# A third queue for q's stacked rows, with changed places for the gate load, the last maxima and the last tile's orders

### What is the reference?

```python
def fp4(x):                       # blocks of 16 along the last dim
    scale = max(max(abs(xb), -1) / 6, 1e-12)
    return GRID[searchsorted(MID, abs(xb / scale))] * sign(xb) * scale
q = layernorm(x) @ Wq + bq;  k = ctx @ Wk + bk;  v = ctx @ Wv + bv
attn = softmax(q_h @ k_h.T / sqrt(32))            # 16 heads
x = x + tanh(g_xattn) * (concat(attn @ v_h) @ Wo + bo)
n = layernorm(x)
h = silu(fp4(n) @ fp4(w_gate).T) * (fp4(n) @ fp4(w_up).T)
return x + tanh(g_ffn) * (fp4(h) @ fp4(w_down).T)
```

### What does the change do?

GpSimd issues the third band of q's stack in every chunk, in place of SyncE, with its own pair of semaphores, and waits for them are added on TensorE and ScalarE. The second half of the spread weights is made after GpSimd's first such copies. The load of `w_gate` is issued by ScalarE before the first normalisation, not behind it. The second chunk's normalisation moves from VectorE to ScalarE, between its second and third q output. The two last weight maxima cross the partitions in bank 7 between the score maxima, not in bank 6 ahead of them. The last chunk's score maxima rotate over four banks up to the eighth group, and over two from there. A residual load is issued after the transposes of the first tiles. In the last tile ScalarE takes its first silu between the previous tile's high parts.

```diff
-        STACK = 16 * (3 * G + 1)
+        STACK, THIRD = 16 * (2 * G + 1), 16 * G
         def max_bank(i, n):
-            return bank[2 + n % (2 if i == last else 4)]
+            return bank[2 + n % (2 if i == last and n >= 8 else 4)]
 # sync
                         stack_rows(i + 1, 0, qh)
                         if i >= 1:
                             store(i - 1, 0)
-                        stack_rows(i + 1, 2, qh)
-                        if i >= 1:
                             store(i - 1, 1)
...
-                    residual(i, 1)
                     if i >= last - 1:
                         tiles.transposed(sp, 0, i - last + 1, i - last + 1)
+                    residual(i, 1)
...
                 stack_rows(0, 0, qh)
-                stack_rows(0, 2, qh)
 # gpsimd
-                spread_weights(1)
+                def stack_third(i):
+                    pool.wait_ge(s["qh_ok"], KT * (i + 1))
+                    if i == 1:
+                        pool.wait_ge(s["wsplit_l"], 3)
+                    for gg in range(G):
+                        g.dma_start(qs[i % 2][2 * DK:3 * DK, gg:H:G, :], qh[DK * gg:DK * gg + DK, :, :]
+                                    ).then_inc(qs_third[i % 2], 16)
...
                     q_low(i + 1, 3)
+                    stack_third(i + 1)
...
                 q_low(0, 3)
+                stack_third(0)
+                spread_weights(1)
 # tensor: max_scores
-                    if i == last and n >= 2:
+                    if i == last and n >= 10:
                         pe.wait_ge(s["m_red"], TC * HG * i + n - 1)
 # tensor: spread_sums
-                        if i == 0:
-                            pe.wait_ge(s["mx_rd"], 4)
-                        if i == 2:
-                            pe.wait_ge(s["mx_rd"], 5)
+                    if hg == 1 and i in (0, 2):
+                        pe.wait_ge(s["mx_rd"], 4 + i // 2)
 # tensor: body
-                        if i in (1, 3):
-                            pe.wait_ge(s["of_ok"], HG * i)
-                            maxima_across(4 + i // 2, bank[6], w_max[:, i // 2:i // 2 + 1])
                     pe.wait_ge(qs_dma[i % 2], STACK * (i // 2 + 1))
+                    pe.wait_ge(qs_third[i % 2], THIRD * (i // 2 + 1))
                     for n in range(TC * HG):
                         if i in (1, 3) and n == 2:
-                            maxima_everywhere(4 + i // 2, bank[6], 1)
+                            pe.wait_ge(s["rd_ok"], i)
+                            maxima_across(4 + i // 2, bank[7], w_max[:, i // 2:i // 2 + 1])
+                        if i in (1, 3) and n == 4:
+                            maxima_everywhere(4 + i // 2, bank[7], 1)
                         max_scores(i, n)
 # scalar: setup
                 a.copy(kh, kf).then_inc(s["k_h"], 1)
+                act.dma_start(gu_raw[:, 0, :, :], w_gate.rearrange("(t p) n -> p t n", p=P)).then_inc(ld_raw[0], 16)
...
                 wq_high(wq_halves[1])
-                act.dma_start(gu_raw[:, 0, :, :], w_gate.rearrange("(t p) n -> p t n", p=P)).then_inc(ld_raw[0], 16)
 # scalar: q_out
                         act.wait_ge(qs_dma[(i - 1) % 2], STACK * ((i - 1) // 2 + 1))
+                        act.wait_ge(qs_third[(i - 1) % 2], THIRD * ((i - 1) // 2 + 1))
 # scalar: before the chunks
                 for mt in range(KT):
                     q_out(0, mt)
+                    if mt == 1:
+                        normalised(1)
 # vector: body, chunks 1 and 3; the setup loses normalise(1)
-                    if i in (1, 3):
-                        maxima_diagonal(4 + i // 2, bank[6], 1)
                     for n in range(TC * HG):
                         maximum(i, n)
+                        if i in (1, 3) and n == 1:
+                            maxima_diagonal(4 + i // 2, bank[7], 1)
                         if i in (1, 3) and n == 4:
-                            maxima_read(4 + i // 2, bank[6], w_all[:, i // 2:i // 2 + 1])
+                            maxima_read(4 + i // 2, bank[7], w_all[:, i // 2:i // 2 + 1])
 # scalar: feed-forward tiles
+            if i == last:
+                h_high(*prev(j, p), i - 1, 0)
+                act.wait_ge(s["h_ok"], count(*prev(j, p), NC, NC))
+                silu(act, j, p, i, 0)
+                h_high(*prev(j, p), i - 1, 1)
+                h_high(*prev(j, p), i - 1, 2)
+                h_abs(j, p, i, 0)
+                silu(act, j, p, i, 1)
+                h_abs(j, p, i, 1)
+                silu(act, j, p, i, 2)
+                h_abs(j, p, i, 2)
+                return
```

More of the change, by code:

```diff
@@ L183, in gated_block @@
         qs_dma = [sem(f"qs_dma{p}") for p in range(2)]
+        qs_third = [sem(f"qs_third{p}") for p in range(2)]
         x1_out = [sem(f"x1_out{n}") for n in range(2)]
@@ L923, in _, with normalised @@
                 a.copy(kh, kf).then_inc(s["k_h"], 1)
+                act.dma_start(gu_raw[:, 0, :, :], w_gate.rearrange("(t p) n -> p t n", p=P)).then_inc(ld_raw[0], 16)
                 def wq_high(c):
                     a.activation(wqh[:, :, c], wq_raw[:, :, c], ACT.Copy, scale=cwq).then_inc(s["wsplit_h"], 1)
[L928 to L931, removed]
+                def normalised(i):
+                    act.wait_ge(s["shift_ok"], i + 1)
+                    if i == 1:
+                        act.wait_ge(s["xt_ps"], KT)
+                    for t in range(TC):
+                        a.activation(xc[:, t, :], (x_next if i == 1 else xc)[:, t, :], ACT.Identity, bias=shift[:, t:t + 1],
+                                     scale=rstd[:, t:t + 1]).then_inc(s["xn_ok"], 1)
+                normalised(0)
                 act.wait_ge(s["fac_ok"], 2)
@@ L1134, in normalise @@
                     dve.wait_ge(s["shift_ok"], i + 1)
-                    if i == 1:
-                        dve.wait_ge(s["xt_ps"], KT)
                     for t in range(TC):
-                        d.tensor_scalar(xc[:, t, :], (x_next if i == 1 else xc)[:, t, :], rstd[:, t:t + 1], shift[:, t:t + 1],
+                        d.tensor_scalar(xc[:, t, :], xc[:, t, :], rstd[:, t:t + 1], shift[:, t:t + 1],
                                         ALU.mult, ALU.add).then_inc(s["xn_ok"], 1)
@@ L1387, in _ @@
                 wq_low(2, wq_halves[1])
-                normalise(1)
                 dve.wait_ge(s["ld_v"], 32)
@@ L1882, in body @@
             silu(act, j, p, i, 0)
-            if i < last:
-                tiles.magnitude(act, *nxt(j, p), i + 1)
+            tiles.magnitude(act, *nxt(j, p), i + 1)
             h_abs(j, p, i, 0)
             silu(act, j, p, i, 1)
-            if i < last:
-                tiles.high(act, *nxt(j, p), i + 1)
+            tiles.high(act, *nxt(j, p), i + 1)
             h_abs(j, p, i, 1)
```

### What did one profiled run look like?

One profiled execution on the slowest core, in us unless ns is written; L12 is line 12 of the kernel. 1 busy time (PEld: TensorE's weight loads), 2 busy tenths in 40 slices (PEclk: granted clock), 3 DMA queues, 4 the chain that ended last, 5 costly groups with the idle time before them and its releaser, 6 DMA issues.

```text
span 1069.2 us, 18548 instructions
## 1 busy us (share of the span) xinstructions
PE 1035.2 (97%) x6416; PEld 517.2 (48%) x6416; DVE 919.9 (86%) x1962; ACT 452.2 (42%) x750; POOL 538.7 (50%) x587
## 2 busy tenths in 40 slices
PE   6899999999998999999999999999999999999997
PEld 4455545555454444444444444444444444444443
DVE  6789999898886689998999899989998999899973
ACT  4554665666664533333333333333333333333331
POOL 7365486696674244445435443544354435443532
PEclk9899999999998999999999999999999999999999
DMA  8947776877785734334233423342324232423232
GB/s 264 281 119 248 184 195 156 207 193 181 196 202 144 222 81 94 96 76 93 70 92 77 93 68 94 76 94 70 92 77 92 68 94 76 93 70 92 68 83 57
DMA packets 229404, 131.77 MB, mean 123 GB/s; under 512 B 179037, under 2 KB 196201, under 8 KB 229098
## 3 DMA queue, kind: packets, MB, share of 16 engines
q1 hardware_dynamic: 225106, 124.56, 46.1%
q10 hardware_dynamic: 4248, 6.56, 1.9%
HBM read 57.42 MB, written 19.66 MB: 72 GB/s over the span
## 4 chain that ended last, share of the span: by engine, by line
PE 82%; DVE 7%; POOL 3%; DMA 3%; ACT 2%; issue 1%; SPq 1%; ACTq 0%; DVEq 0%; POOLq 0%
PE bank L1767 42%; PE bank L1813 21%; PE bank L754 5%; PE bank L670 4%; PE bank L782 2%; PE bank L703 2%; PE bank L788 2%; PE bank L768 1%; POOL ohl L473 1%; DVE xc L1138 1%; PE bank L648 1%; DVE nm L1151 1%; DMA xc<-in_x_dram 1%; DVE w_unit L1218 1%; POOL ql L469 1%
## 5 line engine op out<-in xcount | busy, mean ns | idle before, releaser
L1767 PE MATMUL bank<-gate_up,qf 128*128 128x512 f16 (+1 forms) x2304 | 466.3, 363 | 0.9 <-DMA qf<-xhl 0.9
L1767 PEld LDWEIGHTS bank<-gate_up,qf 128*128 128x128 f16 x2304 | 225.2, 98 | 233.0 <-issue 2.9
L1813 PE MATMUL bank<-down_w,h_across 128*128 128x512 f16 x1056 | 234.6, 381 | 3.8 <-DMA h_across<-h_parts 3.0
L1813 PEld LDWEIGHTS bank<-down_w,h_across 128*128 128x128 f16 x1056 | 103.6, 98 | 126.7 <-issue 5.4
L1725 POOL TENSOR_TENSOR h<-h,hsn 128x512 f32<-128x512 f32 (+1 forms) x96 | 93.2, 985 | 141.4 <-DVE hsn L1955 141.4
L1866 ACT ACTIVATE bank<-h 128x512 f32<-128x512 f32 (+1 forms) x96 | 54.3, 566 | 233.0 <-DVE h L1925 229.1
L1733 POOL TENSOR_TENSOR h_parts<-h,h_parts 128x512 f16<-128x512 f32 (+1 forms) x96 | 101.8, 1074 | 0.0
L1857 ACT CAST h_parts<-h 128x512 f16<-128x512 f32 (+1 forms) x96 | 55.9, 583 | 102.0 <-POOL h L1725 102.0
L1151 DVE TENSOR_REDUCE nm<-bank 128x4 f32<-128x512 f32 x128 | 82.8, 685 | 14.8 <-PE bank L703 14.5
L1548 POOL TENSOR_TENSOR xc<-xc,xs 128x512 f32<-128x512 f32 x32 | 33.9, 1059 | 109.9 <-DVE xc L1543 109.9
L1905 DVE TENSOR_TENSOR h<-sg,bank 128x512 f32<-128x512 f32 (+1 forms) x96 | 61.1, 636 | 29.5 <-ACT sg L1846 29.4
(11 more groups left out here) (205 smaller groups left out, 1591.8 us busy)
## 6 DMA issues: line engine op xcount, KB each, us to landing
qs<-qh SPq DMA_DIRECT2D x64, 128.0 KB
xr<-in_x_dram SPq DMA_DIRECT2D x16, 512.0 KB, 4.5
x_after_attention<-xr SPq DMA_DIRECT2D x32, 256.0 KB, 2.9
xc<-x_after_attention SPq DMA_DIRECT2D x32, 256.0 KB, 3.0
yr<-x_after_attention SPq DMA_DIRECT2D x32, 256.0 KB, 3.0
out_dram<-yr SPq DMA_DIRECT2D x32, 256.0 KB, 2.0
xc<-in_x_dram SPq DMA_DIRECT2D x6, 1024.0 KB, 5.2
qs<-ql SPq DMA_DIRECT2D x28, 128.0 KB
```

The source lines that it names most:

```text
L1767: m = nc.tensor.matmul(bank[banks_of(i, c)[half]][:, 0:WIDE[c]], xt[:, a, :], w[:, kt, col:col + WIDE[c]], start=k == 0, stop=k == 3 * KT - 1)
L1813: m = mm(out_bank(i)[:], across(ft, h, i), w[:, ft, :], start=ft == 0 and n == 0, stop=ft == FT - 1 and n == 2)
```

### How fast was the old version?

| what | number |
|---|---|
| time, median of 3 runs | 1067.47 us (1066.61 to 1070.19) |
| the profiled execution: its own time, its span | 1071.03 us, 1069.2 us |
| TensorE busy | 1035.2 us, 97% of the span |
| VectorE, ScalarE, GpSimd busy | 919.9, 452.2, 538.7 us |
| TensorE busy in 25 to 56 us | 26.23 of 31 us, DMA share 0.90 |
| TensorE busy in 205 to 245 us; GpSimd | 39.80 of 40 us; 30.09 us |
| TensorE busy in 420 to 1010 us | 590.00 of 590 us |
| TensorE busy from 1050 us to the end | 12.93 of 19.2 us |
| first normalisation (chunk 0) on ScalarE, 4 instructions from 16.66 us | 2.93 us |
| the chain at the end: 72 first products of the last tile | from 1028.24 us, 14.26 us |
| the chain at the end: TensorE waits for the DMA that transposes h | from 1053.91 us, 3.08 us |

### What was expected?

TensorE was taken to bound the kernel, working 1035.2 us of the 1069.2 us span, so only its idle time could be won. Sum: 1067.5 - 3.5 (start) - 1.5 (maxima) - 2.7 (last tile) + 1.5 (cost) = 1061.3 us, range 1057 to 1066.5.

### Did it help?

Slower: a run takes 0.79% more time than it did.

The changed kernel took 1076.62 us (median of 6 runs, 1074.74 to 1079.67) against 1068.17 us before (6 runs, 1066.61 to 1070.19): a ratio of 1.0079, 95% interval 1.0060 to 1.0098. It is slower, by some 8.4 us. Its profiled execution took 1076.15 us with a span of 1074.3 us, 5.1 us above the span before; that execution of the kernel before, at 1071.03 us, was longer than any of the six.

What follows compares the result with a forecast made beforehand.

Steps and rivals of the forecast that it cites:

- The cost of the issues: Other chunks: four issues per chunk take time on GpSimd, busy about three quarters, and win nothing there; adds 1.5 us.
- The strongest rival: Seven chunks: GpSimd issues cost over 1 us, weight units come 1.5 us late each; 1070.3 us; chance of slower 0.08.
- The start: Before the first scores: earlier third band and gate load win most of TensorE's 3.13 us wait; 3.5 us counted in all.
- ScalarE takes the normalisation: Start, second chunk: 2.93 us on ScalarE instead of 4.40 us on VectorE, last two q outputs some 2 us later.
- The maxima: TensorE's 1.4 us waits for the last weight maximum and for score maxima shrink; wins about 1.5 us.
- The last tile: End of kernel: earlier first silu moves the chain to the last transposes up about 2.7 us, inside TensorE's 3.08 us wait.

### Why was the prediction wrong?

The forecast was 1061.3 us and faster; the kernel took 1076.6 us and is slower than the 1068.2 us before. The main cause is that the four copies that GpSimd now issues in every chunk stand in its order directly ahead of the weight units, 2.27 us in which it computes nothing, and that this reaches TensorE. Moving only the issue behind the units brought the time to 1067.5 us (ratio to before 0.9985, 0.9968 to 1.0002; 1.0079 with the issue ahead of them), with the same copies on the same queue. Putting 2.0 us of idle arithmetic on GpSimd at that place in the old kernel, without any copy, made it 0.58% slower (1075.6 us).

- **The cost of the issues was put at 1.5 us for all chunks.** This step failed. I took GpSimd's busy share, about three quarters, as room for 2 us. But the share says nothing of what waits behind the instruction: the weight units follow at once, ScalarE waits for them, VectorE for ScalarE, and the residual update that frees TensorE's output bank stands behind VectorE's rounding. VectorE's waits for the units grew from 2.2 to 14.8 us, TensorE got 7.7 us of new waits in five chunks, and the chunks became 5.8 us longer even though other parts of the change made them shorter (with the issue moved behind the units they were 3.5 us shorter than before the change, of which an estimated 1.7 us is TensorE's clock, at half for longer in the trace before: 0.51 on the mean of 333 to 340 us).
- **The strongest rival was this mechanism, tied to a wrong price.** It asked for issues of over 1 us each and gave 1070.3 us. The issues measured 0.57 us, less than the 0.64 us of SyncE, and the loss came all the same. The condition should have been where they stand, not what one costs.
- **The start was to win 3.5 us; it lost 2.4 us.** That TensorE stood 3.13 us for q's stack in flight was right; that the issuing set its landing, SyncE's eight copies and the low rows behind the gate load, was not. In seven traces, with two queues or three, gate load early or late, the scores start 14.2 to 14.9 us after q's first copy is issued, and the DMA engines are saturated (share 1.01 from 38 to 52 us in the kernel before). Only with the 3.8 MB of x and w_up held back until q's stack had landed did this fall, to 9.3 us. The Trainium skill states in "DMA: Bandwidth & Descriptors", section "Issuing engines are not separate DMA queues", that DMAs from all engines run on the same 16 DMA engines, and that issuing from several at once saves only the time of issuing. The traces agree: the last of the twelve copies was issued 6.8 us after the start of the first before and 5.1 us after the change, yet the scores came 14.4 and 14.5 us after it. The Trainium skill's page "Perfetto Trace Analysis", section "DMA Optimizations", says that balancing over the issuing engines may help where descriptor generation is the limit and not DMA time; the share of 1.01 shows the other case.
- **ScalarE takes the normalisation in 2.93 us instead of 4.40 us.** It took 2.94 us. But q's first copy went out 1.2 us later (35.81 against 34.61 us), or 1.7 us later counted from the end of that chunk's statistics on GpSimd (5.0 against 3.3 us; the four traces with this normalisation on ScalarE all have 5.0). The forecast had these 2 us, and counted a gain all the same. Since the landing follows q and not the transposes, the delay was what counted and the saving only lengthened TensorE's wait, from 3.1 to 7.3 us. With that normalisation back on VectorE the scores started at 49.16 us and the kernel took 1073.4 us. The long wait was followed by more: TensorE was granted half its clock from 46 to 56 us (0.83 on the mean of those 10 us before), and the score products ran at that level. So the first scores are 1.3 us late and the second chunk's work 2.4 us.
- **The maxima were to win 1.5 us.** The direction held, and the waits shrank by more: that for the last weight maximum, 1.4 us, is gone, and that for score maxima fell by 0.8 us. No run has this part alone.
- **The last tile was to win 2.7 us.** The direction was right, the size in part. The first silu moved up by 2.7 us against TensorE's products, as forecast, but the last transposes by only 1.55 us: two small VectorE operations took 1.52 us instead of 0.42 us, which is the difference. TensorE's wait fell from 3.0 to 1.4 us. The stretch as a whole won 3.1 us, but 1.5 us of that are the last 33 products, which took 7.3 us instead of 8.8 us, at a higher granted clock; with the third queue alone, whose last tile is in the old order, they took 7.3 us as well, and 9.0 us in the kernel with the added arithmetic, in the old order too, so this part is not shown to be owed to the order.

What stays open: how much of the start is lost for good in a typical execution. In two traces, with the third queue alone and with the gate load at its old place, a further stretch from 70 to 77 us ran at a granted clock of 0.51 and 0.55, an estimated 3 us more (7 x 0.49 and 7 x 0.45), and in the others it did not.

### What carries over to other kernels?

Before an instruction, a DMA issue too, is put on an engine that is not the bottleneck, look at the instruction that it pushes back and at who waits for that one; the busy share of the engine doesn't answer this. With the four copies issued ahead of the weight units the kernel took 1076.6 us, and behind them 1067.5 us. Here another queue did not shorten the wait for a transfer, because the issuing was not the limit: look at the DMA share first, and if it is near 1, at which loads could come later. Holding 3.8 MB of loads back brought the first scores 4.4 us forward, but the wait stood in ScalarE's order and cost TensorE 4.7 us there; a place where it holds up nothing was not tried.

### What did the runs show of the hardware?

The two small VectorE operations of the last tile were stretched while GpSimd was at work on the tile before. The timeline before, with GpSimd idle from 1037.71 us:

```profile
1038.47 0.24 DVE L1918 TENSOR_SCALAR hs<-ham,w_powers 128x32 f32<-128x32 f32 x1
...
1039.13 0.18 DVE L1923 TENSOR_SCALAR hrc<-hrc 128x32 f32<-128x32 f32 x1
```

After, with GpSimd's subtractions running beside them:

```profile
1043.90 2.02 POOL L1746 TENSOR_TENSOR h_parts<-h,h_parts 128x512 f16<-128x512 f32 x2
...
1044.02 1.07 DVE L1941 TENSOR_SCALAR hs<-ham,w_powers 128x32 f32<-128x32 f32 x1
...
1045.51 0.45 DVE L1946 TENSOR_SCALAR hrc<-hrc 128x32 f32<-128x32 f32 x1
```

They took 1.07 and 0.45 us, not 0.24 and 0.18 us. The rest of the trace after shows that this is no accident. From 420 us on, the first of them stands 91 times: 57 times with no GpSimd instruction beside it, always at 0.24 us, and 34 times with one, at 0.36 to 0.56 us and once at 1.07 us. In 33 of the 34 it ended 0.03 to 0.05 us after the GpSimd instruction; in the last tile GpSimd's two instructions are one row, and their boundary is not seen. The reciprocal between the two took 0.35 us in both kernels. That GpSimd's work is what holds this operation up is thus likely, but no run varies it.

A wait of TensorE can cost more than itself. The stretches of the start after (time, busy time and instructions of PE, PEld, DVE, ACT and POOL, then the granted clock, DMA share, GB/s):

```profile
38.00:46.00 8.00, 4.38 (x20) 1.78 (x19) 6.25 (x16) 4.03 (x3) 6.28 (x20) 1.00 1.00 251
46.00:56.00 10.00, 5.66 (x32) 3.72 (x33) 3.46 (x5) 4.33 (x7) 3.96 (x2) 0.50 1.05 323
56.00:60.00 4.00, 4.00 (x41) 2.57 (x39) 3.82 (x7) 1.45 (x2) 2.37 (x2) 0.98 0.07 27
```

After, the clock was granted at 0.50, 1.2 GHz, from 46 us, while TensorE stood, until the scores had been under way for some 6 us; before, it was at 0.50 from 50 to 52 us and back at full by 54 us, 0.83 on the mean of 46 to 56 us. The same happened on a smaller scale in chunk 4: behind the wait of 2.35 us single output products took 0.63 us where those ahead of it took 0.38 us.
